# Attention probabilities transposed in 64-row halves, row sums by matmuls, and a new order of the work of a step

## The diff under test

- A transpose of 128 rows by 125 columns becomes two of 64 rows by 125 columns. The halves are now row halves: bank `pt_bank(gg, half)` gets 64 of the 128 rows, for all six column tiles. The copies keep their size (125x384), with another layout of the destination.
- On TensorE the transposes of head 0 (of step `m - 1`) stand ahead of the scores of step `m`, those of head 1 behind them. On VectorE the copy out of bank 1 stands ahead of the two mask instructions. ScalarE's order is as it was.
- The 16 DMA transfers a period are gone. Eight matmuls with a 0/1 matrix (`pick`) put the row sums where they are inverted, at step 0; VectorE scales them by the gate at step 1.
- VectorE's other work is set at other steps, and so are the tiles of `weigh`; GpSimd normalizes before it splits the keys, and splits the queries last.

```diff
-            def turn_probs(m, gg, half):
-
-                for k in range(HALF):
-                    t = half * HALF + k
-                    last = pe.transpose(pt_ps[pt_bank(gg, half)][0:TT, k * P:(k + 1) * P],
-                                        probs[gg][:, t * TT:(t + 1) * TT], ident[:, :])
-                last.then_inc(turned, 1)
+            def turn_probs(gg):
+
+                for t in range(NT):
+                    for half in range(2):
+                        rows = slice(half * DH, (half + 1) * DH)
+                        last = pe.transpose(pt_ps[pt_bank(gg, half)][0:TT, t * DH:(t + 1) * DH],
+                                            probs[gg][rows, t * TT:(t + 1) * TT], ident[rows, rows])
+                        if t == NT - 1:
+                            last.then_inc(turned, 1)
+
+            def sum_rows(u, slot):
+
+                pe.wait_ge(pt_act, (u + 1) * (3 * NJ) - 1)
+                pe.sem_inc(pe_passed, 1)
+                for r in range(NR):
+                    for gg in range(2):
+                        rows = slice(DH * gg, DH * (gg + 1))
+                        last = pe.matmul(row_sums_ps[rows, r * NJ:(r + 1) * NJ], pick[:, r, :],
+                                         row_sum[:, slot, gg, :], start=True, stop=True)
+                last.then_inc(summed, 1)
...
                 for j in range(NJ):
                     m = u * NJ + j
                     late = exists(m - 1, SLOTS)
-                    if here:
-                        scores(u, slot, j)
-
                     if late:
                         pe.wait_ge(expd, m * 2 - 1)
                         await_(pe, pt_act, m * 3 - 3)
-                        turn_probs(m - 1, 0, 0)
                         await_(pe, pt_dve, m - 1)
...
-                        turn_probs(m - 1, 0, 1)
-                        pe.wait_ge(expd, m * 2)
-                        turn_probs(m - 1, 1, 0)
-                        pe.wait_ge(pt_act, m * 3 - 2)
-                        turn_probs(m - 1, 1, 1)
+                        pe.sem_inc(pe_passed, 1)
+                        turn_probs(0)
+
+                    if here:
+                        scores(u, slot, j)
+
+                    if late:
+                        pe.wait_ge(expd, m * 2)
+                        pe.wait_ge(pt_act, m * 3 - 2)
+                        if before and j == 1:
+                            pe.wait_ge(inverted, u)
...
+                        pe.sem_inc(pe_passed, 1)
+                        turn_probs(1)
...
                     if before and 1 <= j <= 4:
-                        weigh(u - 1, 1 - slot, 1, {1: (0,), 2: (1, 2), 3: (3, 4), 4: (5,)}[j])
+                        weigh(u - 1, 1 - slot, 1, {1: (0, 1), 2: (2, 3), 3: (4,), 4: (5,)}[j])
...
+                    if before and j == 0:
+                        sum_rows(u - 1, 1 - slot)
...
-                act.activation(probs_part(j, gg, half), pt_ps[pt_bank(gg, half)][0:TT, 0:HALF * P],
-                               ACT.Copy).then_inc(pt_act, 1)
+                act.activation(probs_part(j, gg, half), turned_part(gg, half), ACT.Copy).then_inc(pt_act, 1)
...
             def invert(u):
-                dve.wait_ge(sums_in, (u + 1) * 256)
+                dve.wait_ge(summed, u + 1)
...
+                    if late:
+                        probs_out(u - int(j < 1), (j - 1) % NJ)
                     if here:
                         mask_and_max(m, 0, j, (slot * NJ + j) * 2)
                         mask_and_max(m, 1, j, (slot * NJ + j) * 2 + 1)
-                    if late:
-                        probs_out(u - int(j < 1), (j - 1) % NJ)
                     if before and j == 0:
                         turn_back(u - 1, 0)
-                    if nxt and j == 0:
+                        invert(u - 1)
...
+                    if nxt and j == 2:
                         turn_keys(u + 1, 1 - slot)
```

More of the change, by code:

```diff
@@ L127, in attention @@
         row_sum = sb("row_sum", [P, 2, 2, NJ])
-        sums = sb("sums", [P, NR, NJ])
         row_inv = sb("row_inv", [P, NR, NJ])
@@ L133, in attention @@
         same = sb("same", [P, P])
+        pick = sb("pick", [P, NR, DH])
         s_ps = [ps(f"s_ps{i}", 1024) for i in range(2)]
@@ L137, in attention @@
         o_ps = ps("o_ps", 512)
-        sums_ps = pt_ps[1][:, HALF * P:HALF * P + NJ]
+        row_sums_ps = pt_ps[2][:, HALF * P:HALF * P + NR * NJ]
+        sums_ps = pt_ps[2][:, HALF * P + NR * NJ:HALF * P + NR * NJ + NJ]
         gates_in = sem("gates_in")
@@ L143, in attention @@
         marked = sem("marked")
+        picked = sem("picked")
         gated = sem("gated")
@@ L168, in attention @@
         weighed = sem("weighed")
-        sums_in = sem("sums_in")
+        summed = sem("summed")
         inverted = sem("inverted")
@@ L213, in probs_part, with turned_part @@
             c = int(j >= CH[0])
-            return probs_t[c][gg][:, j - c * CH[0], half * HALF:(half + 1) * HALF, :]
+            return probs_t[c][gg][:, j - c * CH[0], :, half * DH:(half + 1) * DH]
+        def turned_part(gg, half):
+            return pt_ps[pt_bank(gg, half)][0:TT, 0:NT * DH].rearrange("p (t q) -> p t q", q=DH)
         def x_pair_of(u, n, j0, j1):
@@ L241, in load_values @@
                 sp.dma_start(values[slot][:, :, :], values_view[batch_of(u), n & 3]).then_inc(values_in[slot], 16)
[L243 to L254, removed]
             def store_pair(u, n):
@@ L275, in period @@
                 slot = n & 1
-                if exists(u - 1, PAIRS):
-                    spread_sums(u - 1, 1 - slot)
                 if exists(u - 2, PAIRS):
@@ L314, in _ @@
                                    channel_multiplier=1).then_inc(marked, 1)
+            pool.memset(pick[:, :, :], 0.0).then_inc(picked, 1)
+            pool.wait_ge(marked, 2 * NR)
+            pool.wait_ge(picked, 1)
+            for r in range(NR):
+                rows = slice(PJ * r, PJ * (r + 1))
+                pool.tensor_copy(pick[rows, r, :], same[rows, 0:DH]).then_inc(picked, 1)
             pool.wait_ge(powered, 2)
@@ L386, in period @@
                 slot = n & 1
-                if exists(u + 1, PAIRS):
-                    split_keys(u + 1, 1 - slot)
                 if exists(u - 1, PAIRS):
@@ L391, in period @@
                     add_x(u - 1, n - 1, 1 - slot, 0)
+                if exists(u + 1, PAIRS):
+                    split_keys(u + 1, 1 - slot)
                 if next_batch(u, n):
@@ L395, in period @@
                     normalize_x(u + 1, n + 1)
-                    split_queries(u + 1, 1 - slot)
                 if exists(u - 1, PAIRS):
@@ L399, in period @@
                     add_x(u - 1, n - 1, 1 - slot, 1)
+                if exists(u + 1, PAIRS):
+                    split_queries(u + 1, 1 - slot)
             deviation(0)
@@ L462, in period @@
                     late = exists(m - 1, SLOTS)
+                    if late:
+                        pe.wait_ge(expd, m * 2 - 1)
+                        await_(pe, pt_act, m * 3 - 3)
+                        await_(pe, pt_dve, m - 1)
+                        pe.sem_inc(pe_passed, 1)
+                        turn_probs(0)
                     if here:
@@ L466, in period @@
                     if late:
-                        pe.wait_ge(expd, m * 2 - 1)
-                        await_(pe, pt_act, m * 3 - 3)
-                        turn_probs(m - 1, 0, 0)
-                        await_(pe, pt_dve, m - 1)
-                        if next_batch(u, n) and j == 0:
-                            sum_partitions(batch_of(u + 1), 0, NJ, sums_ps)
+                        pe.wait_ge(expd, m * 2)
+                        pe.wait_ge(pt_act, m * 3 - 2)
+                        if before and j == 1:
+                            pe.wait_ge(inverted, u)
                         if next_batch(u, n) and j == 1:
                             pe.wait_ge(stat_v, batch_of(u + 1) * STEPS + 2)
-                        if next_batch(u, n) and j == 2:
-                            sum_partitions(batch_of(u + 1), 1, NJ, sums_ps)
                         if next_batch(u, n) and j == 3:
                             pe.wait_ge(stat_v, batch_of(u + 1) * STEPS + 7)
-                        turn_probs(m - 1, 0, 1)
-                        pe.wait_ge(expd, m * 2)
-                        turn_probs(m - 1, 1, 0)
-                        pe.wait_ge(pt_act, m * 3 - 2)
-                        turn_probs(m - 1, 1, 1)
+                        pe.sem_inc(pe_passed, 1)
+                        turn_probs(1)
                     if here and j == 5:
@@ L491, in period @@
                     if before and 1 <= j <= 4:
-                        weigh(u - 1, 1 - slot, 1, {1: (0,), 2: (1, 2), 3: (3, 4), 4: (5,)}[j])
+                        weigh(u - 1, 1 - slot, 1, {1: (0, 1), 2: (2, 3), 3: (4,), 4: (5,)}[j])
+                    if next_batch(u, n) and j in (0, 2):
+                        pe.wait_ge(pt_act, m * 3 - 1)
```

(46 more changed lines are left out.)

## What the kernel has to compute

```python
def _L0_xattn_ref(q, k, v, start_pos, mask):   # 32 heads, 8 kv heads, width 64
    xq = q.reshape(b, s, N_KV_HEADS, N_REP, HEAD_DIM)
    xk = k.reshape(b, t, N_KV_HEADS, HEAD_DIM)
    xv = v.reshape(b, t, N_KV_HEADS, HEAD_DIM)
    scores = jnp.einsum('bsgrd,btgd->bgrst', xq, xk) / math.sqrt(HEAD_DIM)
    scores = scores + mask
    probs = jax.nn.softmax(scores.astype(jnp.float32), axis=-1).astype(q.dtype)
    out = jnp.einsum('bgrst,btgd->bsgrd', probs, xv)
    return out.reshape(b, s, N_HEADS * HEAD_DIM)
...
x = x + jnp.tanh(g_xattn[0]) * _L0_xattn_ref(_layernorm(x, axis=-1), ctx_1024, ctx_1024, 0, mask_SxS2_ff0)
x = x + jnp.tanh(g_ffn[0]) * _L0_ffn_ref(_layernorm(x, axis=-1), L0_ffn_up, L0_ffn_down, L0_ffn_perm)
```

## Baseline

| what | value |
|---|---|
| time, median of 3 runs | 3357.14 us (3353.32 to 3357.54) |
| profiled execution's own time; its span | 3345.82 us; 3344.0 us |
| PE busy | 2820.3 us (84%) |
| DVE busy | 2247.9 us (67%) |
| ACT busy | 1896.2 us (57%) |
| POOL busy | 1403.5 us (42%) |
| mask and maximum (L602), 128x750, DVE | x896, 802.0 us, 932 ns each |
| exponential (L511), 128x750, ACT | x896, 824.2 us, 920 ns each |
| copy of three transposed tiles, ACT (L520) and DVE (L611) | x1344, 479 ns each; x448, 553 ns each |
| 600 to 1200 us of the span | PE 544.72 us busy, DVE 397.94, ACT 372.46, POOL 228.26; granted clock 0.94 |

### Its profile

How to read it: one execution, slowest core, us unless ns; L and a number is a source line. 1 busy time by engine, 2 the same in 40 slices (tenths; PEclk the granted TensorE clock), 3 DMA queues, 4 the chain that set the end, 5 groups by cost and what they waited for, 6 DMA issues and landing times. The chain is left out here.

```text
span 3344.0 us, 62964 instructions
## 1 busy us (share of the span) xinstructions
PE 2820.3 (84%) x17412; PEld 1991.7 (60%) x17412; DVE 2247.9 (67%) x4099; ACT 1896.2 (57%) x3679; POOL 1403.5 (42%) x1050
## 2 busy tenths in 40 slices
PE   5998998989989899988989989896388888888754
PEld 3555555555556555555555556554377777777654
DVE  4766666666666666667666666665279999999621
ACT  3665665656666666656656656564255556555411
POOL 3433333334334333333333334331567766677300
PEclk9999999999999999999989999998689999999867
DMA  5322313313132231313313132211322222222199
GB/s 83 57 54 42 58 33 63 55 36 63 37 55 51 49 60 36 58 39 58 58 38 57 37 55 50 48 37 23 95 69 101 100 77 96 78 100 83 66 357 330
DMA packets 656638, 245.71 MB, mean 73 GB/s; under 512 B 498032, under 2 KB 646384, under 8 KB 648432
## 3 DMA queue, kind: packets, MB, share of 16 engines
q1 hardware_dynamic: 646256, 153.06, 22.8%
q0 software_dynamic: 4608, 58.72, 4.5%
q10 hardware_dynamic: 5376, 29.37, 2.3%
HBM read 151.99 MB, written 88.11 MB: 72 GB/s over the span
## 5 line engine op out<-in xcount | busy, mean ns | idle before, releaser
L602 DVE CUSTOM_DVE_ANT_0 neg_scores<-s_ps,mask_sb 128x750 f32<-128x750 f32 x896 | 802.0, 932 | 497.9 <-PE s_ps L427 490.5
L511 ACT ACTIVATE probs<-neg_scores,neg_max 128x750 f32<-128x750 f32 x896 | 824.2, 920 | 377.0 <-DVE neg_max L602 359.8
L520 ACT ACTIVATE probs_t<-pt_ps 125x384 f32<-125x384 f32 x1344 | 600.1, 479 | 513.4 <-PE pt_ps L436 512.1
L436 PE MATMUL pt_ps<-ident,probs 128*125 128x128 f32 x5376 | 848.7, 304 | 0.1
L436 PEld LDWEIGHTS pt_ps<-ident,probs 128*125 128x125 f32 x5376 | 708.3, 201 | 157.2 <-issue 103.6
L452 PE MATMUL o_ps<-probs_t,values 125*64 125x512 f32 (+1 forms) x3072 | 693.6, 567 | 0.9 <-DVE att L618 0.9
L427 PE MATMUL s_ps<-k_hi,q_hi 64*128 64x512 f32 (+1 forms) x1792 | 283.0, 395 | 202.0 <-DVE neg_max L602 167.7
L981 DVE TENSOR_TENSOR hid_lo<-hid,hid_hi 128x896 fp32r<-128x896 f32 x256 | 417.6, 1671 | 47.3 <-ACT hid_hi L962 46.3
L427 PEld LDWEIGHTS s_ps<-k_hi,q_hi 64*128 64x128 f32 x1792 | 138.3, 191 | 513.2 <-DVE neg_max L602 269.2
L956 ACT ACTIVATE hid<-up_ps 128x896 f32<-128x896 f32 x256 | 235.3, 919 | 363.5 <-PE up_ps L921 341.4
L452 PEld LDWEIGHTS o_ps<-probs_t,values 125*64 125x64 f32 x3072 | 187.3, 141 | 227.2 <-issue 177.0
(11 more groups left out here) (73 smaller groups left out, 3799.5 us busy)
## 6 DMA issues: line engine op xcount, KB each, us to landing
x_raw<-in_x_dram SPq DMA_DIRECT2D x256, 112.0 KB, 3.0
x1t_scratch<-x1t_sb SPq DMA_DIRECT2D x128, 224.0 KB, 3.1
z_in<-zt_scratch SPq DMA_DIRECT2D x28, 1024.0 KB, 16.6
out_dram<-z_out ACTq DMA_DIRECT2D x112, 256.0 KB, 6.3
values<-in_ctx_dram SPq DMA_DIRECT2D x64, 375.0 KB
keys<-in_ctx_dram SPq DMA_DIRECT2D x256, 92.0 KB
sums<-row_sum SPq DMA_DIRECT2D x1024, 0.9 KB, 1.7
keys<-in_ctx_dram SPq DMA_DIRECT2D x256, 1.8 KB
```

What stands on the lines that cost most here:

```text
L436: last = pe.transpose(pt_ps[pt_bank(gg, half)][0:TT, k * P:(k + 1) * P], probs[gg][:, t * TT:(t + 1) * TT], ident[:, :])
L511: act.activation(probs[gg][:, :], neg_scores[gg][:, :], ACT.Exp, bias=neg_max[:, s:s + 1], scale=-1.0, accum_out=row_sum[:, s // (2 * NJ), ...
L520: act.activation(probs_part(j, gg, half), pt_ps[pt_bank(gg, half)][0:TT, 0:HALF * P], ACT.Copy).then_inc(pt_act, 1)
L602: dve.tensor_tensor_reduce(out=neg_scores[gg][:, :], in0=s_ps[gg][:, 0:T], in1=mask_sb[:, j, :], scale=-1.0, scalar=3.0e38, op0=ALU.add, o ...
```

## A guess before measuring

A serial loop of 5.4 us a step was taken to bound the kernel: 7 x 5.4 + 0.5 = 38.3 us a period against 35.6, over 64 periods +173 us, plus something for batch changes: 3535 us, range 3400 to 3680.

## Timing with the edit

The edit cost 5.7% of the run time.

The changed kernel took 3548.29 us (median of 4 runs, 3535.35 to 3549.94) against 3355.23 us before: a ratio of 1.057, with a 95% interval of 1.0541 to 1.06. It is 193 us slower.

A forecast was written before the change was run, and what follows sets the result against it.

The forecast's parts named there:

- closed ring: Scores, first mask, first exponential, two copies and head 0's transposes run in series: 5.4 us (5.2 to 5.7) in every step.
- the saving on transposes: On TensorE, transposes cost 1.9 us a step; half goes if row halves overlap as well as the column count allows.
- The wait for row sums: VectorE's wait for the sums by DMA, 2.4 us a period, goes.
- TensorE woke: Waking TensorE inside the series of one step was put at about 0.33 us.
- The row-sum matmuls: At step 0, behind a copy of ScalarE, they add about 0.5 us a period.
- the steps around a change of batch: Batch changes were to add "something more" to the +173 us, giving about 3535 us.

## Looking back

### Why the prediction was right

The forecast was 3535 us, slower, with a range of 3400 to 3680 us; the kernel took 3548.29 us against 3355.23 us.

**The main cause, as forecast.** With the transposes of head 0 ahead of the next scores on TensorE, one step became a closed ring: scores, first mask, first exponential, two copies, transposes, scores. It takes 5.17 us in steady state and none of the 107 steps from 600 to 1200 us is under 5.16, while before the median step at full clock took 4.75 us and some took 3.4 to 3.8 us. Three runs show it. With the order of TensorE and VectorE within a step put back in the changed kernel the time fell from 3548.29 to 3309.01 us; with the new order alone put into the kernel before (3356.52 us when measured again beside these runs) it rose to 3687.22 us; and with ScalarE's two copies moved out of the ring, and nothing else touched, the step fell to 4.56 us and the time to 3209.02 us. In the first two the orders of TensorE and VectorE changed together. The traces place TensorE's in the ring and VectorE's beside it, as each first mask is released by the scores after 0.7 us of idle time; no run changed one without the other.

**Less TensorE work didn't help.** The forecast was that the saving on transposes would be off the path. TensorE's busy time fell by 77 us while the span grew by 190 us, and idle time before the transposes went from 0.0 to 105.2 us in 600 us.

**The wait for row sums went, as forecast.** It fell from 40.3 to 8.1 us in 600 us. With half transposes and the old order of a step, the kernel with row sums by matmuls and the moved work of VectorE, GpSimd and TensorE took 3309.01 us and the one without them 3494.55 us, so these parts together are worth 185 us there. How that splits between the matmuls, the moved work and the granted clock (0.99 and 0.92) wasn't run.

**Terms that were off and offset one another.** The ring was put at 5.4 us and is 5.17, mostly because TensorE woke in 0.14 us after the copies and not in 0.33. The row-sum matmuls were put at 0.5 us a period; their step takes 5.41 us, 0.24 more than its neighbours. On the other side, the sum had only some 5 to 7 us in all for the steps around a change of batch, one of which takes 7.6 to 7.7 us, and nothing for stretches at a lower clock: 38 of 107 steps, 5.79 us on average against 5.38 at full clock. The mean step came to 5.50 us (109 steps in 600 us). That the forecast is within 14 us of the time is partly luck.

**What I didn't see.** I took half transposes for a plain saving. Put alone into the kernel before, they cost 138 us (3356.52 to 3494.55 us). Interleaved halves need both of a head's PSUM banks from the start, and head 1 shares bank 0 with head 0, so TensorE waits 0.67 us a step for ScalarE's copy. The Trainium skill states the rule behind the pairing, in "TensorEngine Tiling (Array Packing)", section "Gotcha 1: PSUM Pressure": different row tiles write to different PSUM banks. The kernel keeps to it, and no run here puts both row groups into one bank, so it stays untested. In this kernel the pairing turned a bank needed late into one needed at once. In the new order the scores stand between the transposes of the two heads and hide the copy: the transposes of head 1 start without a gap. So the new order removed a wait that the halves had brought, and the ring took more than that back.

In one chain of measured kernels: before 3356.5 us, half transposes +138, row sums by matmuls and moved work -185, new order +239, which ends at the changed kernel's 3548.3 us. That these add up is no check, as each is the difference of two kernels in the chain. The sizes hold in this sequence: put in first, the new order cost 331 us.

**The clock is not the main cause.** Over 70 to 2100 us the granted clock was 0.94 before and 0.93 after. At full clock alone the changed kernel's steps average 5.38 us and those with the old order put back 4.95 us; 0.43 us x 448 steps is 193 us of the 239 us between these two. The other 46 us are what is left over; they are put down to the clock (0.93 and 0.99), without a run of their own.

### What to carry to other kernels

Before moving an instruction ahead of another on an in-order engine, follow what it waits for once around all engines: if the way leads back to the instruction that it now holds up, no step can be shorter than the sum of that ring, however little each engine has to do (here 5.17 us, with 5.19 us as the median step at full clock). To shorten such a ring, look for work in it that only stands in a queue's order: ScalarE's two copies needed nothing from the exponential ahead of them, and the swap took the change from 5.7% slower to 4.4% faster. When work is split to run in pairs, check which buffers the pair needs at once that the single one needed in turn.

### What was not expected of the hardware

**Two row groups.** Six whole 128x125 transposes took 0.85 us (142 ns each). Twelve half ones with row groups in turn took 0.65 us (54 ns each); in one row group at a time they took 1.60 us (133 ns each). The first and the last of these hold pauses of about 0.1 us at either end of a group. Within a group the trace has the starts of whole ones 109 ns apart, and those of halves in one row group 109 ns apart too, while with row groups in turn two start every 109 ns. So half the rows and half the moving columns buy nothing by themselves; the pair is what pays. The Trainium skill says in "TensorE: Matmul & The Clock Gate", section "Part 3: Packing small matmuls — row/col tiling", that a weight load overlaps a running matmul only when their row groups differ. The pace measured here fits that rule, but the trace doesn't prove it, as a matmul's end is modelled.

**The granted clock follows the order of the work.** Over 70 to 2100 us it was 0.93 in the changed kernel, 0.99 with the old order put back and 0.98 with ScalarE's copies first, all with the same TensorE instructions. In the changed kernel it fell from the 2.4 GHz level towards the 1.2 GHz one within a step, after a stretch in which TensorE was busy for 3.35 of 5 us. The windows of that kernel (busy time of each engine, then granted clock, DMA share, GB/s):

```profile
1020.00:1025.00 5.00, 3.35 (x40) 2.62 (x40) 3.22 (x8) 2.98 (x8) 1.40 (x2) 1.00 0.18 30
1025.00:1029.00 4.00, 3.68 (x34) 3.59 (x34) 0.88 (x2) 1.57 (x4) 1.77 (x2) 0.60 0.33 90
```

Why one order is granted more than another is left open here. The kernel before had 0.94 and, with half transposes alone, 0.92; no run isolated it.
